# A spectral tokenizer with attention: begin of the inverse half taken apart, four mode-weight buffers, constants on two queues, second ring loaded behind the last store

### What is the reference?

```python
# tokens of an image batch x (32, 64, 64, 3), by four spectral layers of width 64
h = x @ fc0_w + fc0_b                                  # (32, 64 channels, 64, 64)
for l in range(4):
    xf = rfft2(h)
    of = zeros_like(xf)
    of[:, :, :16, :16] = einsum('bixy,ioxy->boxy', xf[:, :, :16, :16], w1r[l] + 1j * w1i[l])
    of[:, :, -16:, :16] = einsum('bixy,ioxy->boxy', xf[:, :, -16:, :16], w2r[l] + 1j * w2i[l])
    y = irfft2(of) + einsum('bihw,oi->bohw', h, pw_w[l]) + pw_b[l]
    h = gelu((y - mean(y)) * rsqrt(var(y) + 1e-5) * gamma[l] + beta[l])   # per channel, over b, h, w
h = gelu(h @ fc1_w + fc1_b) @ fc2_w + fc2_b            # (32, 64, 64)
h = concatenate([h, txt], axis=1)                      # (32, 192, 64)
h = h + attention(layernorm(h))     # linear attention, 8 heads, then a two-layer block on [x, message]
h = h + ffn(layernorm(h))           # 30 iterations: tanh nudge, h * sigmoid(h), layernorm, 64x64 product
```

### What was edited?

The mode weights get four buffers in place of two, the two new ones in the arena; blocks 1 and 2 wait for the transforms that used the memory, and blocks 4 to 7 for the product that last used their buffer. `stage_two` copies the first seven blocks' share of two quads ahead of the last block. At the begin of the inverse half the four turns write four PSUM banks, the row products alternate between two pairs of banks, and the staging of quad 2 comes after all reads. In `sums` the pointwise products come before the wait for the rows of the quad, in every quad. The second ring's loads are issued after the last store of a layer, and 22 of the attention's constants are issued by ScalarE's queue.

```diff
...
         XT = [ARENA[:, i * 8192:(i + 1) * 8192] for i in range(2)]
         X1S = [WM[:, 0, :], X1[:, :]]
+        MW = [WM[:, 1, :], WM[:, 0, :], ARENA[:, 8192:12288], ARENA[:, 12288:16384]]
...
         psT = [PS[0][:, 0:512], PS[0][:, 512:1024]]
         psS = [PS[1][:, 0:512], PS[1][:, 512:1024]]
         psY = PS[2:4]
+        psT4 = psT + psS
+        psR = [psS, [PS[3][:, 0:512], PS[3][:, 512:1024]]]
...
-        s_wl = [[sem(f"mode_w_loaded{i}{u}") for u in range(2)] for i in range(2)]
+        s_wl = [[sem(f"mode_w_loaded{j}{u}") for u in range(2)] for j in range(4)]
...
                         eng.nop().then_inc(s_pace, 1)
                         eng.wait_ge(s_st[k % 4], ST_CREDIT + L * 16 * STORED + STORED)
                         load_forward(0, k - 4)
-                        eng.wait_ge(s_st[k % 4], ST_CREDIT + L * 16 * STORED + 2 * STORED)
-                        load_forward(0, k)
                     store(NQ - 1, k)
+                for k in range(4, NK):
+                    eng.nop().then_inc(s_pace, 1)
+                    eng.wait_ge(s_st[k % 4], ST_CREDIT + L * 16 * STORED + 2 * STORED)
+                    load_forward(0, k)
...
             def mode_weights(L, c):
                 for u in range(2):
-
-                    eng.wait_ge(s_mx, L * 16 + 2 * c + u + 1)
-                    if c == 1:
+                    if c >= 4:
+
+                        eng.wait_ge(s_mx, MX_CREDIT + L * 16 + 2 * (c - 4) + u + 1)
+                    elif c == 1 and u == 0:
                         eng.wait_ge(s_s2, S2_CREDIT + (L * NQ + 6) * 2 + 2)
-                    eng.dma_start(WM[:, 1 - c % 2, u * 2048:(u + 1) * 2048],
-                                  t["modew"][L * 8 + c, :, u * 2048:(u + 1) * 2048]).then_inc(s_wl[c % 2][u], 16)
+                    elif c == 2 and u == 0:
+                        eng.wait_ge(s_s1, S1_CREDIT + (L * NQ + 7) * 2 + 2)
+                    eng.dma_start(MW[c % 4][:, u * 2048:(u + 1) * 2048],
+                                  t["modew"][L * 8 + c, :, u * 2048:(u + 1) * 2048]).then_inc(s_wl[c % 4][u], 16)
...
-            def modes(L, c, i, first):
-
+            def modes(L, c, j, round):
+
+                i = j % 2
                 for u in range(2):
-                    pe.wait_ge(s_wl[i][u], 16 * (L * 4 + first + 1))
+                    pe.wait_ge(s_wl[j][u], 16 * (L * 2 + round + 1))
                     pe.wait_ge(s_xa, L * 16 + c * 2 + u + 1)
                     pe.wait_ge(s_xlo, L * 16 + c * 2 + u + 1)
                     pe.wait_ge(s_xhi, L * 16 + c * 2 + u + 1)
...
                                 m = (u * 2 + x) * KY + kyh * 8 + kyp
                                 at = x * 512 + kyp * 64
                                 last = pe.matmul(PS[i * 2 + u][kyh * 64:kyh * 64 + 64, at:at + 64],
-                                                 WM[:, 1 - i, m * 64:m * 64 + 64],
+                                                 MW[j][:, m * 64:m * 64 + 64],
                                                  XC[i][:, m, :, :].rearrange("p f b -> p (f b)"), start=True, stop=True)
                     last.then_inc(s_mx, 1)
...
-            def turn(L, q, i, g):
+            def turn(L, q, i, g, begin=False):

                 Q = L * NQ + q
                 if g == 0:
                     pe.wait_ge(s_yq, (Q + 1) * 2)
-                pe.wait_ge(s_t3e, Q * 4 + g + 1)
+                pe.wait_ge(s_t3e, Q * 4 + (2 if begin else g + 1))
                 for j in range(4):
                     at = ((g % 2) * 4 + j) * 256 + (g // 2) * 128
-                    last = pe.transpose(psT[g % 2][:, j * 128:j * 128 + 128], YQ[i][:, at:at + 128], ID[:, :])
+                    last = pe.transpose((psT4[g] if begin else psT[g % 2])[:, j * 128:j * 128 + 128], YQ[i][:, at:at + 128], ID[:, :])
                 last.then_inc(s_t3, 1)
...
-            def rows(L, q, i, n):
+            def rows(L, q, i, n, begin=False):

                 Q = L * NQ + q
                 if n == 0:
                     pe.wait_ge(s_t3e, T3E_CREDIT + (Q + 1) * 4)
-                pe.wait_ge(s_s3e, Q * 8 + 2 * n + 2)
+                pe.wait_ge(s_s3e, Q * 8 + (max(2, 2 * n) if begin else 2 * n + 2))
                 pe.nop().then_inc(s_go, 1)
                 for s in range(2):
                     for hh in range(2):
                         bp = s ^ hh
-                        last = pe.matmul(psS[s][64 * hh:64 * hh + 64, :], C3[64 * bp:64 * bp + 64, 64 * hh:64 * hh + 64],
+                        last = pe.matmul(psR[n % 2 if begin else 0][s][64 * hh:64 * hh + 64, :], C3[64 * bp:64 * bp + 64, 64 * hh:64 * hh + 64],
                                          T3[i][64 * bp:64 * bp + 64, n * 512:n * 512 + 512], start=True, stop=True)
                     last.then_inc(s_s3, 1)
...
             def sums(L, q, i, k):

                 Q = L * NQ + q
-                if k == 0:
-                    pe.wait_ge(s_s3e, S3E_CREDIT + (Q + 1) * 8)
                 pe.wait_ge(s_hc, HC_CREDIT + L * 128 + 64 + q * NK + k + 1)
                 pe.wait_ge(s_ye, Q * NK + k + 1)
                 pe.nop().then_inc(s_go, 1)
...
                         pe.matmul(psY[k % 2][64 * s:64 * s + 64, hh * 512:hh * 512 + 512],
                                   PW[64 * bp:64 * bp + 64, 64 * s:64 * s + 64],
                                   YC[64 * bp:64 * bp + 64, k % 4, hh * 512:hh * 512 + 512], start=True, stop=False)
+                if k == 0:
+                    pe.wait_ge(s_s3e, S3E_CREDIT + (Q + 1) * 8)
+                    pe.nop().then_inc(s_go, 1)
                 for r in range(4):
                     for hh in range(2):
                         at = hh * 512 + r * 128
...
                     if finish:
                         sums(L, q - 1, 1 - i, k)
                     if prepare and k in ROWS_AT:
-                        rows(L, q, i, ROWS_AT[k])
+                        rows(L, q, i, ROWS_AT[k], begin=not finish)
                     if ahead and k in TURN_AT:
...
-                with pe.Fori(0, 4) as h:
-                    for i in range(2):
-                        modes(L, h * 2 + i, i, h)
+                with pe.Fori(0, 2) as h:
+                    for j in range(4):
+                        modes(L, h * 4 + j, j, h)
                 pe.wait_ge(s_pwl, 64 * (L + 1))
                 for g in range(4):
-                    turn(L, 0, 0, g)
+                    turn(L, 0, 0, g, begin=True)
                 inverse(L, 0, 0, finish=False)
                 with pe.Fori(0, 3) as h:
...
-            def read_turned(L, q, i, g):
+            def read_turned(L, q, i, g, begin=False):
                 Q = L * NQ + q
                 act.wait_ge(s_t3, T3_CREDIT + Q * 4 + g + 1)
                 if g == 0:
                     act.wait_ge(s_s3, Q * 8 + 1)
                 t3 = T3[i].rearrange("p (o z kk) -> p o z kk", z=2, kk=16)[:, :, g // 2, (g % 2) * 8:(g % 2) * 8 + 8]
-                act.activation(t3, psT[g % 2].rearrange("p (kk o) -> p o kk", o=64), ACT.Copy).then_inc(s_t3e, 1)
+                act.activation(t3, (psT4[g] if begin else psT[g % 2]).rearrange("p (kk o) -> p o kk", o=64), ACT.Copy).then_inc(s_t3e, 1)
...
                         read_modes(L, 6 + i, i, u)
                 act.wait_ge(s_prm, 32 * (L + 1))
                 for g in range(4):
-                    read_turned(L, 0, 0, g)
+                    read_turned(L, 0, 0, g, begin=True)
...
+            def stage_two(L):
+
+                for blocks, kxs in ((7, slice(0, 28)), (8, slice(28, 32))):
+                    dve.wait_ge(s_mxe, MXE_CREDIT + L * 16 + 2 * blocks)
+                    for q in range(2):
+                        if blocks == 7:
+                            dve.wait_ge(s_t3, (L * NQ + q) * 4 + 4)
+                        for ri in range(2):
+                            copied = dve.tensor_copy(yqv[q][:, :, :, kxs, ri], yv[:, :, q * 4:q * 4 + 4, kxs, ri])
+                            if blocks == 8:
+                                copied.then_inc(s_yq, 1)
...
-            def read_rows(L, q, i, g):
+            def read_rows(L, q, i, g, begin=False):
                 Q = L * NQ + q
                 dve.wait_ge(s_s3, S3_CREDIT + Q * 8 + g + 1)
                 if g == 0:
                     dve.wait_ge(s_y, Q * 8 + 8)
                 m = (g % 2) * 64 + (g // 2) * 16
                 dve.transpose(S4[i].rearrange("p (r m) -> p m r", r=32)[:, m:m + 16, :],
-                              psS[g % 2].rearrange("p (m zk) -> p m zk", zk=32)).then_inc(s_s3e, 1)
+                              psR[g // 2 % 2 if begin else 0][g % 2].rearrange("p (m zk) -> p m zk", zk=32)).then_inc(s_s3e, 1)
...
             def inverse(L, q, i, finish=True, prepare=True, following=True):
                 for k in range(NK):
                     if prepare and k in ROWS_AT:
-                        read_rows(L, q, i, ROWS_AT[k] * 2)
-                        read_rows(L, q, i, ROWS_AT[k] * 2 + 1)
```

(27 more changed lines are left out.)

### Where does the old version spend its time?

One profiled execution on the slowest core, in us unless ns is written; L12 is line 12 of the kernel. 1 busy time (PEld: TensorE's weight loads), 2 busy tenths in 40 slices (PEclk: granted clock), 3 DMA queues, 4 the chain that ended last, 5 costly groups with the idle time before them and its releaser, 6 DMA issues. The chain is left out here.

```text
span 2664.8 us, 84053 instructions
## 1 busy us (share of the span) xinstructions
PE 2073.7 (78%) x33048; PEld 1332.3 (50%) x33074; DVE 1794.1 (67%) x3201; ACT 1748.0 (66%) x1973; POOL 260.2 (10%) x180
## 2 busy tenths in 40 slices
PE   2565679957779966878985888997886587888886
PEld 0233555525665534574542574552222466777775
DVE  4444458879758869847878956882000478999998
ACT  2333444457558877667876756887997347888886
POOL 0000000000000000000000000000000204444444
PEclk9777899989989988999997999999999599999999
DMA  5333469997459998567998656996544100000001
GB/s 188 146 145 144 155 236 357 362 368 254 159 223 345 363 343 274 190 253 253 362 353 296 221 215 219 363 359 222 157 148 113 19 2 1 0 0 0 0 0 24
DMA packets 198271, 521.74 MB, mean 196 GB/s; under 512 B 43548, under 2 KB 46684, under 8 KB 189916
## 3 DMA queue, kind: packets, MB, share of 16 engines
q1 hardware_dynamic: 187868, 485.63, 51.9%
q10 hardware_dynamic: 9216, 33.56, 3.3%
q0 software_dynamic: 1024, 0.27, 0.1%
HBM read 347.13 MB, written 172.23 MB: 195 GB/s over the span
## 5 line engine op out<-in xcount | busy, mean ns | idle before, releaser
L634 ACT ACTIVATE y_in<-y_in,bn_scale_shift 128x1024 f32<-128x1024 f32 x348 | 425.2, 1234 | 57.6 <-DMA y_in<-y_scratch 33.0
L675 ACT ACTIVATE row_modes<-ps,layer_params 128x1024 f32<-128x1024 f32 x256 | 284.5, 1112 | 180.8 <-PE ps L519 144.0
L427 PE MATMUL ps<-arena,c_w_forward 32*32 32x512 f32 x4096 | 201.6, 792 | 219.4 <-DVE mode_weights L814 102.9
L519 PEld LDWEIGHTS ps<-c_w_inverse,arena 64*128 64x128 f32 x4096 | 251.4, 189 | 208.9 <-issue 208.9
L513 PE MATMUL ps<-y_in,pointwise_w 64*64 64x512 f32 x2048 | 276.1, 608 | 43.9 <-DVE arena L850 18.9
L850 DVE STREAM_TRANSPOSE arena<-ps 128x512 f32<-128x512 f32 x256 | 250.6, 1052 | 81.8 <-PE ps L498 80.8
L519 PE MATMUL ps<-c_w_inverse,arena 64*128 64x128 f32 x4096 | 300.7, 287 | 0.0
L807 DVE STREAM_TRANSPOSE arena<-y_in 128x1024 f32<-128x1024 f32 x160 | 190.9, 1223 | 162.6 <-ACT y_in L621 141.2
L640 ACT ACTIVATE modes<-ps 128x512 f32 (+1 forms) x128 | 125.6, 1085 | 181.3 <-PE ps L442 172.0
L856 DVE BATCH_NORM_STATS2 bn_stats<-row_modes 128x512 f32 (+1 forms) x256 | 171.3, 669 | 108.0 <-ACT row_modes L675 105.8
L1180 POOL TENSOR_TENSOR tokens_normed<-tokens_normed,ffn_bias 128x768 f32<-128x768 f32 x120 | 219.0, 1825 | 231.0 <-DVE tokens_normed L1706 231.0
(11 more groups left out here) (198 smaller groups left out, 3572.9 us busy)
## 6 DMA issues: line engine op xcount, KB each, us to landing
y_in<-y_scratch SPq DMA_DIRECT2D x412, 512.0 KB, 5.5
mode_weights<-in_modew SPq DMA_DIRECT2D x64, 1024.0 KB, 7.4
y_scratch<-row_modes SPq DMA_DIRECT2D x256, 256.0 KB, 4.5
y_scratch<-row_modes SPq DMA_DIRECT2D x512, 128.0 KB, 4.7
mode_weights<-y_scratch SPq DMA_DIRECT2D x100, 512.0 KB, 5.0
y_scratch<-y_in ACTq DMA_DIRECT2D x64, 512.0 KB, 3.7
mode_weights<-x_parts SPq DMA_DIRECT2D x96, 72.0 KB
x_parts<-modes SPq DMA_DIRECT2D x12, 192.0 KB, 2.6
```

The source lines that it names most:

```text
L427: last = pe.matmul(ps1[cb][32 * j:32 * j + 32, :], C1[row, wh, :], xts[i][row, j * 32:j * 32 + 32, wh, n * 16:n * 16 + 16], start=(wh == 0 ...
L519: last = pe.matmul(psY[k % 2][:, at:at + 128], s4s[i][64 * hh:64 * hh + 64, k * 4 + r, :], C4[64 * hh:64 * hh + 64, :], start=False, stop= ...
L634: act.activation(chunk, chunk, ACT.Gelu, bias=SS[:, 1:2], scale=SS[:, 0:1]).then_inc(s_hc, 1)
L675: act.activation(YO[k % 4], psY[k % 2][:, :], ACT.Identity, bias=PRM[:, 2:3]).then_inc(s_ye, 1)
```

### How fast was the old version?

| what | value |
|---|---|
| median of 3 runs | 2662.46 us (2660.29 to 2668.74) |
| the profiled execution | 2666.52 us, its span 2664.8 us |
| TensorE matmul busy | 2073.7 us (78%) |
| VectorE busy | 1794.1 us (67%) |
| ScalarE busy | 1748.0 us (66%) |
| mean granted TensorE clock | 0.924 of full speed |
| HBM traffic | 347.13 MB read, 172.23 MB written, 195 GB/s over the span |

### What happened to the run time?

The kernel now needs 1.7% less time.

| | before | changed |
|---|---|---|
| median | 2661.38 us (4 runs, 2657.39 to 2668.74) | 2617.06 us (4 runs, 2612.98 to 2622.21) |
| ratio | | 0.9831 (95% interval 0.9803 to 0.986) |
| span of the profiled execution | 2664.8 us | 2613.8 us |

The account below looks back on a forecast made before the run. It took TensorE and ScalarE to bound the mode products' step, and TensorE and DMA to fill the inverse loop. Four layers at 11.3 us plus 8.5 us in the attention gave 54 us less: 2609 us, range 2596 to 2632.

Parts of the forecast that it names:

- The begin: From the first stage copy to the first pointwise product, 20.8 us with little overlap before: 7.0 us a layer less.
- the eight reads of the rows: Begin of the inverse: row products in two bank pairs, eight reads back to back in 7.8 us, not 11.5: 3.7 us less.
- the pointwise products: Begin of the inverse: placing them ahead of the wait gains 1.1 us a layer.
- The turns into four banks: Begin of the inverse: four turn banks gain 0.6 us a layer.
- The staging: Begin of the inverse: seven eighths of it move under the last products, 1.9 us less before the first turn.
- The late stage copies: Begin of the inverse: they may hold a turn for 0.3 us.
- The mode products: Each layer: four buffers cut a half's step from 2.59 to near 2.15 us; about ten steps gain 4.3 us.
- The attention's constants: Attention's start, once: on two queues the constants land near 2077, before the first turn; gain 8.5 us.
- ScalarE's squares: Attention's start: they come about 1 us later with the constants on two queues.
- The loop "does not shorten": Inverse loop: full on TensorE and DMA alike (136.75 of 140 us, share 1.01), so it moves earlier but keeps its length.
- the warning of a slower end: Full DMA returns the earlier start as chunk waits; late second ring stalls ScalarE some 5 us a layer: 2675 us; slower 0.02.
- The second ring: Its loads behind a layer's last store: effect near zero, as its chunks are wanted some 7 us after that store.

### Why was the prediction right in sum and wrong in several steps?

The forecast was 2609 us in a range of 2596 to 2632; 2617 us was measured. **The main cause of the gain is the begin of the inverse half (from the last mode product to the first width product) taken apart, with the pointwise products put ahead of the wait: these edits alone, with two weight buffers, constants and second ring as before, gave 2617.4 us, where the whole change gave 2617.1 us and the kernel before 2661 to 2667 us.** In the profile of those edits alone the begin is 38.1 us shorter in four layers and the loop 4.8 us.

- **The begin: right in its main term, but a term was missing.** The forecast was 7.0 us a layer, 28.0 us in sum; the changed kernel shows 33.0 us (4.6 up to the first turn, 28.4 from there to the first width product). In layer 1 (of 0 to 3) the eight reads of the rows took 4.2 us off where 3.7 was forecast (11.44 to 7.29 us), the pointwise products 1.3 where 1.1 was.
  - *The clock, which no term had.* The turns into four banks were to give 0.6 us. In layer 1 it took 1.7 us less from the first turn to the first row product (4.73 to 3.07 us), but at a granted clock of 1.00 in place of 0.50. With the same four banks at 0.50, in the run in which blocks 2 to 7 load only 32 of 2048 columns of weights, it took 4.55 us: 0.2 us less than with two banks, so some 1.5 of the 1.7 us went with the clock. Other layers, at clocks between, put the banks' own share at 0 (4.36 with four, 4.37 with two, both at 0.61) to 0.7 us (3.53 at 0.66, 4.24 at 0.68). In the kernel before, TensorE stood still for 3.7 to 3.9 us ahead of the turns, which then ran at 0.50 to 0.68 in all four layers; with the edits of the begin alone it stood still for 1.7 us, and they ran at 1.00 in all four; with the whole change for 2.6 to 2.8 us, and they ran at 1.00 in three of four. That the shorter stand kept the clock up is how these rows read; it was not tested by itself.
  - *The staging.* It gave 1.2 us a layer of 1.9: the last products had become so quick (1.9 us a half) that four copies of 1.1 us no longer fit behind the seventh block's read and ahead of the last product's. With two buffers they do fit, and the first turn comes 1.7 us after the last product instead of 2.7; in the run with few weights, whose products were quicker still, it came 4.0 us after it.
  - *The late stage copies.* They were to hold a turn for 0.3 us; they hold the first turn of the loop for 1.20 us in each layer, which counts in the loop's stretch.
- **The mode products: the step that missed most.** The step that TensorE and ScalarE were to bound near 2.15 us a half promised 4.3 us a layer, 17.2 in sum; 7.6 came. (Of the six old steps that it was read from, five ended with the weights' DMA and one, by 1.11 us, with VectorE's operands.) The weights were there, as said, and the second pass over four blocks was faster than forecast. But the loop's body had grown from two blocks to four, and in the first pass TensorE stood in stops of 0.6 to 3.2 us for its code, which comes by DMA beside the weight loads: 16.9 us in sum, and 8.6 us more of busy time for the same products than where the stops were gone. The stops lie 125 products apart and in the middle of halves of 64, whose waits for weights and operands all stand ahead of their first product. Two runs show the cause. Writing all eight blocks out, with the same loads and waits, put such stops into the last four blocks too, made the mode products 19.3 us longer and raised the instruction queue's packets from 123 to 139. Cutting the loads of blocks 2 to 7 to 32 of 2048 columns, with the code unchanged, left no stop over 0.2 us and 128.7 us in place of 154.2. From the first mode product to the first width product the full change takes 212.9 us in sum, a second profile with the same code in this stretch (GpSimd's sums held back) 215.8, and the edits of the begin with two buffers 215.7: no gain of the four buffers is shown.
- **The attention's constants: landed as forecast, then given back.** The first turn came 10.0 us sooner, where 8.5 was forecast, but the rest of the attention took 7.0 us longer; net 3.0. The first product on the constants started 11.3 us sooner, counted from the first load. But ScalarE's squares, said to come about 1 us later, began 3.8 us later (14.7 us after the first load in place of 10.9) and were not done when the constants came, and the preparation between that product and the first turn, which needs ScalarE, took 1.3 us longer. The earlier constants also let GpSimd start its sums while VectorE still wrote the normed tokens: those six writes took 8.00 us where they had taken 3.70, and the turns waited 0.56 us before each of the last three groups. TensorE, which had stood still that often, kept a granted clock of 0.50 of full speed (1.2 GHz) through the products that followed: the turns took 3.0 us longer and the first 64 products 7.09 us instead of 3.79. The Trainium skill, page "SBUF — State Buffer", section "SBUF: two separate sides", says that VectorE with two SBUF inputs and GpSimd reading SBUF share a port pair that one of them locks for a whole instruction. The trace agrees in the main: once GpSimd had begun, a write started every 1.68 us, a little under the 1.85 us that a write (0.62 us, six in 3.70) and one of GpSimd's sums (1.23 us, six in 7.38) take in turn. With GpSimd's sums held until the six writes were done, the writes took 3.70 us again and the stretch from the first load to the end 594.8 us, against 604.8 before and 601.7 in the changed kernel.
- **The loop "does not shorten": 6.5 us less in sum, of a size that is not firm.** The same loop code in the run with GpSimd's sums held back took 737.2 us, only 1.7 less than the 738.9 before; all five kernels with the new order lie 1.7 to 6.5 us under the one profile before. Inside the loop TensorE's waits for VectorE's last row read fell from 10.0 to 0.6 us in four layers, as the pointwise products of each quad now fill them. But waits of 4.8 us for the late stage copies came in, and waits for chunks rose from 24.6 to 26.5 us, the thing that the warning of a slower end had pointed at. All waits together fell by 2.7 us (35.0 to 32.3), and changed by less than 1 us in the four other profiles. The rest is busy time for the same products, 703.9 to 700.1 us: the loops of the kernel before began at a granted clock of 0.50 to 0.61 in their first 2 us in every layer, those of the changed kernel at 1.00.
- **The second ring: near zero, as said, as far as the profiles can tell.** The forward half differs by 0.7 us and the end of the layers by 0.3 us between the two profiles, where the forward half of unchanged code varies by 10 us.

The total was close by luck, because the misses had both signs: the mode products and the attention fell 15 us short of their terms (9.6 + 5.5), the begin and the loop brought 11.5 us more (5.0 + 6.5), a good part of it by the clock that the forecast had left out.

What stays open: the forward half, whose code is the same in all kernels here, took between 792 and 802 us in the six profiles, so whole-program differences under 10 us are not read as effects; the small terms above are read from their own stretches. That the edits of the begin alone and the whole change have the same time is therefore not read as proof that the other edits give nothing: by stretches the whole change is some 8 us ahead (4.0 in the attention, 2.8 from the first mode product to the first width product, 1.7 in the loop). Of these only the attention's is firm: three profiles with the early constants and GpSimd's sums beside the writes agree there within 0.1 us. Which of the begin's edits brought what was read from stretches and not run one by one.

### What carries over to other kernels?

A longer loop body is not free where the DMA is full: its first pass pays for the code, so a loop entered once and run twice has little time to earn it back; look for "issue" stops in the first pass that the second lacks. When a wait is removed, see which two engines now work at the same time: a start that came 10 us sooner cost 7 us because VectorE and GpSimd met. And read the granted clock of a short stretch beside its waits: the turns here took 1.7 us less mostly because the clock was 1.00 in place of 0.50, and a forecast from the old rows carried the old clock along.

### What did the runs show of the hardware?

- Code fetch is visible in the page: each two blocks of products more in the body cost 8 packets on the instruction queue over four layers (115 to 123 with four blocks in the loop, 139 with all eight written out), and stops of up to 3.2 us each, 125 products apart, beside weight loads that kept the DMA at a share of 0.88; at a share of 0.21 the same code ran through.
- Mode products that never waited ran at 1.9 us a half, where the isolated halves of the kernel before showed 2.08 us each. The row of 256 products lasts 7.68 us, but the next row starts 7.48 us after it: a row's length holds the end of its last product too, so a step forecast from the row of a short group was too long.
- The turns behind the mode products ran at a granted clock of 0.50 to 0.68 in all four layers where TensorE had stood still for 3.7 to 3.9 us ahead of them (kernel before), and at 1.00 in all four where it had stood still for 1.7 us (edits of the begin alone).
